# Attention scores per head on 64-row tiles instead of on zero-padded pairs and three float32r products

**Profiler page.** How to read it: one execution, slowest core, us unless ns; L and a number is a source line. 1 busy time by engine, 2 the same in 40 slices (tenths; PEclk the granted TensorE clock), 3 DMA queues, 4 the chain that set the end, 5 groups by cost and what they waited for, 6 DMA issues and landing times. The chain is left out here.

```text
span 2934.2 us, 77376 instructions
## 1 busy us (share of the span) xinstructions
PE 2868.0 (98%) x22096; PEld 2345.2 (80%) x22096; DVE 2021.9 (69%) x9789; ACT 2124.2 (72%) x8121; POOL 1326.2 (45%) x2155
## 2 busy tenths in 40 slices
PE   7699999999999999999999999999999999999997
PEld 5578888888888888888888888888888888888876
DVE  4476767767676777767677776767777676767764
ACT  2377777777777777777777777777777777777773
POOL 2344444444444444444444444444444444444441
PEclk9899999999999999999999999999999999999997
DMA  6400000100000010000000000010000010000000
GB/s 151 108 2 0 0 0 0 37 16 0 0 0 0 21 31 0 0 0 0 21 31 0 0 0 0 0 42 11 0 0 0 0 37 16 0 0 0 0 0 15
DMA packets 55345, 39.60 MB, mean 13 GB/s; under 512 B 20140, under 2 KB 49940, under 8 KB 55316
## 3 DMA queue, kind: packets, MB, share of 16 engines
q1 hardware_dynamic: 55236, 38.75, 4.7%
q10 hardware_dynamic: 80, 0.49, 0.1%
HBM read 31.89 MB, written 1.05 MB: 11 GB/s over the span
## 5 line engine op out<-in xcount | busy, mean ns | idle before, releaser
L1329 POOL TENSOR_TENSOR L_c_probs<-L_c_probs,L_c_part 128x480 f32<-128x480 f32 x384 | 378.9, 987 | 590.3 <-DVE L_c_part L1466 590.3
L1238 ACT ACTIVATE L_probs<-L_masked,L_least 128x128 f32<-128x128 f32 x1536 | 597.8, 390 | 58.0 <-DVE L_least L1446 49.5
L1238 ACT ACTIVATE L_c_probs<-L_c_masked,L_c_least 128x120 f32<-128x120 f32 x1536 | 583.1, 385 | 3.2 <-DVE L_c_least L1446 3.1
L1329 POOL TENSOR_TENSOR L_probs<-L_probs,L_part 128x512 f32<-128x512 f32 x384 | 399.1, 1039 | 291.7 <-DVE L_part L1466 291.7
L999 PE MATMUL bank<-L_kT,L_qT 128*128 128x256 f32 x1536 | 413.0, 391 | 3.9 <-DVE L_least L1446 3.8
L1446 DVE CUSTOM_DVE_ANT_0 L_masked<-bank,L_sa_mask_now 128x128 f32<-128x128 f32 x1536 | 352.0, 283 | 85.9 <-PE bank L999 83.5
L1446 DVE CUSTOM_DVE_ANT_0 L_c_masked<-bank,L_ca_mask_now 128x120 f32<-128x120 f32 x1536 | 337.4, 274 | 78.1 <-PE bank L1011 75.1
L1412 DVE COPY L_kT<-bank 64x512 f32<-64x512 f32 x384 | 264.5, 689 | 151.2 <-PE bank L966 145.1
L999 PEld LDWEIGHTS bank<-L_kT,L_qT 128*128 128x128 f32 x1536 | 262.1, 190 | 66.7 <-issue 39.5
L1238 ACT ACTIVATION_READ_ACCUMULATOR L_c_probs<-L_c_masked,L_c_least 128x1 f32 x1536 | 293.7, 191 | 0.0
L1238 ACT ACTIVATION_READ_ACCUMULATOR L_probs<-L_masked,L_least 128x1 f32 x1536 | 287.0, 187 | 0.0
(11 more groups left out here) (177 smaller groups left out, 6270.1 us busy)
## 6 DMA issues: line engine op xcount, KB each, us to landing
comb_q<-in_caqT SPq DMA_DIRECT2D x6, 512.0 KB, 4.9
comb_o<-in_L_xattn_ca_ow SPq DMA_DIRECT2D x6, 512.0 KB, 5.7
L_wk<-in_sa_k SPq DMA_DIRECT2D x6, 512.0 KB, 3.2
L_wq<-in_L_xattn_sa_q SPq DMA_DIRECT2D x6, 512.0 KB, 4.3
L_wv<-in_sa_v SPq DMA_DIRECT2D x6, 512.0 KB, 5.7
L_sa_wo<-in_L_xattn_sa_ow SPq DMA_DIRECT2D x6, 512.0 KB, 3.3
L_cq<-L_cq_all SPq DMA_DIRECT2D x6, 512.0 KB, 2.9
L_co<-L_co_all SPq DMA_DIRECT2D x6, 512.0 KB, 2.9
```

The costliest lines, as they stand in the source:

```text
L1238: last = nc.scalar.activation(probs[g % 2][:, j, :], masked[g % 2][:, j, :], ACT.Exp, bias=least[:, h:h + 1], scale=-1.0, accum_out=total[ ...
L1329: nc.gpsimd.tensor_tensor(probs[g % 2][:, :, :], probs[g % 2][:, :, :], bcast(part[:, g * GH:(g + 1) * GH], [S, GH, w]), ALU.mult).then_in ...
```

**Starting point.**

| what | before |
|---|---|
| time, median of 3 runs | 2940.33 us (2934.49 to 2940.45) |
| span of the profiled execution | 2934.2 us |
| TensorE busy (matmuls) | 2868.0 us, 98% |
| TensorE weight loads (overlap the matmuls) | 2345.2 us, 80% |
| ScalarE busy | 2124.2 us, 72% |
| VectorE busy | 2021.9 us, 69% |
| GpSimd busy | 1326.2 us, 45% |
| mean granted TensorE clock | 0.990 |

**Computes.**

```python
# L2: B=16 sequences, S=128 tokens, 120 context rows of 64 channels, H=16 heads of D=64, FF=512, L=6 layers
def _mha(s, t, kv_w, q_w, o_w, o_b, mask):
    kv = s @ kv_w
    k, v = jnp.split(kv, 2, axis=-1)
    q = t @ q_w
    k, v, q = (_heads(k), _heads(v), _heads(q))
    scores = jnp.einsum('bhqd,bhkd->bhqk', q, k) * D ** (-0.5)
    scores = jnp.where(mask[:, None] == 0, jnp.float32(-1000000000.0), scores)
    attn = jax.nn.softmax(scores, axis=-1)
    o = jnp.einsum('bhqk,bhkd->bhqd', attn, v)
    o = o.transpose(0, 2, 1, 3).reshape(t.shape[0], t.shape[1], H * D)
    return o @ o_w + o_b

def step(t, p):                       # one layer
    skv, sq, sow, sob, ckv, cq, cow, cob, w1, b1, w2, b2, pg, pb = p
    tn = _ln(t, norm_g, norm_b)
    t = _mha(tn, tn, skv, sq, sow, sob, tgt_mask) + t
    tn = _ln(t, norm_g, norm_b)
    t = _mha(src, tn, ckv, cq, cow, cob, src_mask) + t
    tn = _ln(t, pg, pb)
    t = t + (jax.nn.relu(tn @ w1 + b1) @ w2 + b2)
    return (t, None)
```

**Change tried.** Scores are made per head: the 64 rows of the head's half of the partitions hold queries and keys, and the two heads of a pair write to two banks. Eight heads form a group, so self and cross scores have two groups each instead of four, and all four groups of a batch use the same two banks one after another. Cross scores are one float32 product. The zero padding of keys, the high and low parts of context and cross queries, and the VectorE subtraction that makes the low parts are gone; the two copies of a key half become one copy. These two are the banks that self and cross scores had each for themselves. The order of TensorE's and VectorE's work in the loop's body is changed with it; ScalarE's and GpSimd's orders stay.

```diff
-        keys_high, keys_low = (buf(f"keys_{k}", [128, 2, SC], F32R) for k in ("high", "low"))
+        keys_now = buf("keys_now", [128, SC])
         ctx_vals = buf("ctx_vals", [SC, CD])
-        own_half = buf("own_half", [128, 2])
-
-        qT, kT = buf("qT", [128, NP, S]), buf("kT", [128, NP, 2, S])
+
+        qT, kT = buf("qT", [128, NP, S]), buf("kT", [128, NP, S])
         v = buf("v", [S, HD])
         oT, c_oT = buf("oT", [128, NP, S]), buf("c_oT", [128, NP, S])
-        cqT_high, cqT_low = (buf(f"cqT_{k}", [128, NP, S], F32R) for k in ("high", "low"))
+        cqT = buf("cqT", [128, NP, S])
...
-        sc_b, csc_b, pt_b, cpt_b, pv_b, cpv_b = banks[0:6]
+        s_b = banks[0:2]
+        pt_b, cpt_b, pv_b, cpv_b = banks[2:6]
...
+        score_users = (("sa0", (masked_done[1],), 1), ("sa1", (masked_done[3],), 1),
+                       ("ca0", (cmasked_done[1],), 0), ("ca1", (cmasked_done[3],), 0))
...
-                    def sa_scores(g):
-
-                        need(q_ready[g // 2], sa_now)
-                        need(k_ready[g // 2][0], sa_now)
-                        need(k_ready[g // 2][1], sa_now)
-                        need(masked_done[(g - 1) % NG], sa_now if g else sa_now - 1)
-                        for j in range(2):
-                            p = 2 * g + j
-                            last = nc.tensor.matmul(sc_b[:, j * 2 * S:(j + 1) * 2 * S], qT[:, p, :], kT[:, p, :, :],
-                                                    start=True, stop=True)
-                        last.then_inc(sc_done[g], 1)
-
-                    def ca_scores(g):
-                        need(cq_ready[g // 2], ca_now)
+                    def scores(i, keys, queries, w, done):
+
+                        for j in range(4):
+                            p = 4 * i + j
+                            for half in range(2):
+                                rows = slice(half * D, (half + 1) * D)
+                                last = nc.tensor.matmul(s_b[half][:, j * w:(j + 1) * w], queries[rows, p, :], keys(rows, p),
+                                                        start=True, stop=True)
+                        last.then_inc(done[i], 1)
+
+                    def sa_scores(i):
+
+                        need(q_ready[i], sa_now)
+                        need(k_ready[i], sa_now)
+                        free(score_users, f"sa{i}")
+                        scores(i, lambda rows, p: kT[rows, p, :], qT, S, sc_done)
+
+                    def ca_scores(i):
+                        need(cq_ready[i], ca_now)
                         need(keys_set, ca_now)
-                        need(cmasked_done[(g - 1) % NG], ca_now if g else ca_now - 1)
-                        for j in range(2):
-                            p = 2 * g + j
-                            parts = ((cqT_high, keys_high), (cqT_high, keys_low), (cqT_low, keys_high))
-                            for i, (q, k) in enumerate(parts):
-                                last = nc.tensor.matmul(csc_b[:, j * 2 * SC:(j + 1) * 2 * SC], q[:, p, :], k[:, :, :],
-                                                        start=(i == 0), stop=(i == 2))
-                        last.then_inc(csc_done[g], 1)
+                        free(score_users, f"ca{i}")
+                        scores(i, lambda rows, p: keys_now[rows, :], cqT, SC, csc_done)
...
                         turn(ca, ca_now, cpt_b, cpT_ready[NG - 1])
                     if run_ff:
                         ca_project()
-                    if run_sa:
-                        sa_scores(1)
                     if run_ca:
                         ca_query(0)
                         ca_query(1)
                     if run_sa:
-                        sa_scores(2)
+                        sa_scores(1)
                     if run_ff:
                         turn(ff, ff_now, cpv_b, coT_ready[NG - 1])
                     if run_sa:
                         sa_values(0)
+                    if run_ff:
+                        feed_up()
+                    if run_sa:
+                        sa_outputs(0)
+                        sa_values(1)
                     if run_ca:
                         ca_scores(0)
                     if run_ff:
-                        feed_up()
-                    if run_sa:
-                        sa_scores(3)
-                        sa_outputs(0)
-                        sa_values(1)
-                    if run_ca:
-                        ca_scores(1)
-                    if run_ff:
                         feed_down()
                     if run_sa:
                         sa_values(2)
                         sa_outputs(1)
-                    if run_ca:
-                        ca_scores(2)
                     if run_qkv:
                         turn(sa, qkv_now, pt_b, pT_ready[NG - 2])
                     if run_ca:
+                        ca_scores(1)
                         ca_values(0)
                     if run_sa:
                         sa_outputs(2)
@@ -1135,8 +1122,6 @@
                         sa_values(3)
                     if run_qkv:
                         key(0)
-                    if run_ca:
-                        ca_scores(3)
                     if run_sa:
                         sa_outputs(3)
                     if run_ca:
...
-                def take_key(i, half):
+                def take_key(i):
 
 
                     need(k_done[i], qkv_now)
-                    need(sc_done[2 * i + 1], qkv_now - 1)
-                    rows = slice(half * D, (half + 1) * D)
-                    copy(kT[rows, 4 * i:4 * i + 4, half, :], pj[i][rows, :].rearrange("p (c k) -> p c k", c=4)).then_inc(k_ready[i][half], 1)
+                    need(sc_done[i], qkv_now - 1)
+                    copy(kT[:, 4 * i:4 * i + 4, :], pj[i][:, :].rearrange("p (c k) -> p c k", c=4)).then_inc(k_ready[i], 1)
...
-                        held(csc_done[NG - 1], ca_now - 1)
-                        for keys, part in ((keys_high, ctxT), (keys_low, ctxT_low)):
-                            last = nc.gpsimd.tensor_tensor(keys[:, :, :], part[:, bass.ds((n - 1) % B, 1), :].to_broadcast([128, 2, SC]),
-                                                           bcast(own_half[:, :], [128, 2, SC]), ALU.mult)
-                        last.then_inc(keys_set, 1)
+                        held(csc_done[1], ca_now - 1)
+                        nc.gpsimd.tensor_copy(keys_now[:, :], rows_of((n - 1) % B, ctxT)).then_inc(keys_set, 1)
...
-                    def mask(g, now, done, bank, mask, mask_set, masked, least, exps, ready, w):
-
-                        held(done[g], now)
+                    def mask(g, now, done, mask, mask_set, masked, least, exps, ready, w):
+
+                        held(done[g // 2], now)
                         held(mask_set, now)
 
                         held(exps[(g - 2) % NG], now if g >= 2 else now - 1)
                         for j in range(GH):
                             h = g * GH + j
-                            last = nc.vector.tensor_tensor_reduce(out=masked[g % 2][:, j, :], in0=bank[:, j * w:(j + 1) * w], in1=mask[:, :],
+                            c = h // 2 % 4
+                            last = nc.vector.tensor_tensor_reduce(out=masked[g % 2][:, j, :], in0=s_b[h % 2][:, c * w:(c + 1) * w], in1=mask[:, :],
...
-                    def ca_query_low(i):
-
-                        need(cq_high_ready[i], ca_now)
-                        nc.vector.tensor_tensor(cqT_low[:, 4 * i:4 * i + 4, :], pj[i][:, :].rearrange("p (c q) -> p c q", c=4),
-                                                cqT_high[:, 4 * i:4 * i + 4, :].bitcast(F32), ALU.subtract).then_inc(cq_ready[i], 1)
...
                         sa_mask_(0)
                     if run_qkv:
                         centre(sa, qkv_now, (n + 1) % B)
+                    if run_sa:
+                        sa_mask_(1)
                     if run_ff:
                         add_out(ca, ff_now, (n - 2) % B, co_done, pj[1], ca_out)
                         stats(ff, ff_now, (n - 2) % B, ca_out)
                     if run_sa:
                         sa_over(0)
-                        sa_mask_(1)
                     if run_ff:
                         centre(ff, ff_now, (n - 2) % B)
                     if run_ca:
-                        ca_query_low(0)
-                    if run_sa:
+                        take_ca_query(1)
+                    if run_sa:
+                        sa_over(1)
                         sa_mask_(2)
-                        sa_over(1)
-                    if run_ca:
-                        take_ca_query(1)
-                        ca_mask_(0)
+                        sa_mask_(3)
                     if run_ff:
                         relu_up()
                     if run_sa:
                         sa_over(2)
                     if run_ca:
-                        ca_query_low(1)
-                    if run_sa:
-                        sa_mask_(3)
```

(110 more changed lines are left out.)

**Effect.** Slower: a run takes 17.9% more time than it did.

| | before | after |
|---|---|---|
| time, median | 2940.38 us | 3464.48 us (3459.01 to 3467.26) |
| ratio | | 1.179 (95% interval 1.177 to 1.181) |
| span of the profiled execution | 2934.2 us | 3464.9 us |
| TensorE busy | 98% | 87% |
| ScalarE, VectorE, GpSimd busy | 72%, 69%, 45% | 60%, 50%, 35% |

The kernel is 18% slower. VectorE lost 284 us of busy time and GpSimd 96 us, as the change meant, and neither made it quicker. TensorE, which showed no idle time in a batch before, now pauses, and its clock falls in every batch. Two lines of the page after: TensorE's busy tenths and granted clock in 40 slices.

The account below looks back on a forecast made before the run. TensorE, with no idle time in a 28.60 us batch, was taken to bound the kernel. Scores falling from 6.9 to 4.7 us save 2.2 us a batch, 210 us over 96 batches: 2940 - 210 = 2730 us, range 2640 to 2850.

Parts of the forecast that it names:

- 210 us saved on the scores: TensorE's self and cross scores: 6.9 us a batch fall to 4.7 us, saving 2.2 us over 96 batches.
- ScalarE's 6.9 us of free time a batch: ScalarE's slack, 28.60 - 21.66 us, of which the saving eats 2.2; hides most mask waiting, up to 0.5 us a batch allowed.
- The sum that gave 2730 us: Whole kernel: 2940 us less 210 us for scores; the allowed ScalarE loss of about 50 us isn't subtracted from the saving.
- at least 1.1 us: ScalarE before the first cross exponentials: idle for at least one mask of four heads, 4 x 274 ns.
- 74 ns: New score instructions on TensorE: priced like output products on 64-column halves, 64 x 74 ns = 4.7 us a batch.
- 55 ns beside a fixed cost of 0.15 us: Alternative score price with a tile-shape change cost: 4.1 us a batch, saving 2.8 us a batch (270 us).
- The strongest way to slower that was named: TensorE scores: non-overlapping row halves take 6.4 us, shared-bank waits 1.1 us a batch; 3000 us; slower in all 0.11.

**Why the prediction was wrong.**

The forecast was 2730 us (2640 to 2850), with 210 us saved on the scores; 3464 us were measured.

**Main cause: the order of work on ScalarE, left as it was, and on VectorE makes TensorE pause, and the clock falls in the wake of the pauses.** Three moves in those two queues, with the scores untouched, took the changed kernel from 3464 to 2956 us: 509 of the 524 us lost. They put ScalarE's copies of transposed probabilities (pT) and outputs ahead of its first cross exponentials, and VectorE's other copy of pT and its first cross reciprocal ahead of the last self reciprocal. Of the 509 us, 210 us are the clock: with TensorE's pauses filled by products that nobody reads, and nothing reordered, the kernel took 3255 us. The rest, 3255 - 2956 = 299 us or 3.1 us a batch, are the pauses themselves; in the batches looked at the two fell from 2.23 + 1.08 to 0.49 us.

**The step that failed: that ScalarE's 6.9 us of free time a batch would hide most of its wait for the first cross mask, so that at most 0.5 us a batch was lost.** The sum that gave 2730 us left out even that. The prediction found the place itself: ScalarE's first cross exponentials wait for a mask that VectorE makes late, and ScalarE idles for at least 1.1 us. In the trace after it idles 2.24 us there. (The mask was put down to the self reciprocal ahead of it; that was done at 1011.81, and the mask started at 1012.83 when TensorE's cross scores were ready.) But the wait was set against ScalarE's free time in a whole batch. What counts is what stands behind the wait in the queue: the copy of pT on which TensorE's next transposes wait, and the last self exponentials, on which VectorE's queue then holds the other copy. Slack later in the batch brings neither sooner. The cost was 5.3 us a batch instead of 0.5.

**The clock wasn't in the sum.** Before, in the batch looked at, TensorE has no idle time and a granted clock of 1.00. After, a pause from about 1013.8 to 1016.0 us is followed from 1016.8 by half clock (1.2 instead of 2.4 GHz) until about 1023.6, in which a cross score group takes 2.00 instead of 1.09 us. The Trainium skill (TensorE: Matmul & The Clock Gate, Part 1, "What's actually happening") calls the throttled clock the default state, which activity releases; the trace agrees, with 1.00 in the batch without pauses and 0.50 behind the pause here.

**The gain on the scores was right, its passing on wasn't.** Row halves do overlap: 16 instructions, the two halves in turns, take 1.09 us, 68 ns each, where 74 ns had been reckoned (or 55 ns beside a fixed cost of 0.15 us, which no run shows), and with the two halves issued one after the other 102 ns. So the scores of a batch, four groups at 1.09 us, fell from 6.9 to 4.4 us, 2.5 us saved where 2.2 had been forecast. The Trainium skill says the same (TensorE: Matmul & The Clock Gate, Part 3): a weight load overlaps a running matmul only where the row group differs; the 1.09 and 1.64 us of a group in turns and by halves agree.

The forecast took it that this saving would shorten the batch. Even with the order mended it doesn't, and 2956 us still lies above the range. With the three moves TensorE's batch is 28.77 us against 28.60. The scores save 2.5 us; 1.1 us are pauses still left (0.61 for the feed-forward normalisation, 0.49 for a copy), and the other TensorE steps are 28.77 - 1.1 - 4.4 = 23.3 us against 28.60 - 6.9 = 21.7 us. Part of these 1.6 us stand beside a change of tile shape: the feed-forward's first product takes 0.89 us ahead of a full-size product and 1.09 us ahead of one on 64-column halves, four transposes 0.41 us ahead of full-size cross scores and 0.58 us ahead of scores on row halves. In the kernel before, eight instructions of a query projection ahead of 64-column products took 1029.74 - 1028.76 = 0.98 us, so perhaps only half of the first difference goes with what follows. The Trainium skill (TensorEngine Tiling, Tiling Modes, "Key Properties") says that changing the tiling mode drains the engine; these tenths of a us fit that, but no run isolates them. Another part may be waits of weight loads, which the idle times of matmuls don't show: for ScalarE's copies the feed-forward's took 34.4 us in the whole run against 0.8 before, the output projection's 24.4 against 1.8. How the 1.6 us divide stays open.

**The rivals.** The strongest way to slower that was named, row halves that don't overlap and waits at the shared banks, isn't what happened: the halves overlap, and in the whole run TensorE waited 2.9 us for masks that freed a bank. The cross scores do come later (9.86 us after the first self scores, against 7.24 before), by their place in TensorE's new order, but with the three moves they come as late (9.85 us) and the kernel takes 2956 us. Not tried: cross scores in banks of their own, or earlier in TensorE's order.

**What to carry to other kernels.**

When work moves in one engine's queue, list for every other in-order queue what stands behind the instruction that now waits, and follow it to the bounding engine; a sum of slack doesn't answer this. Mend such blocks together: ScalarE's move alone gave nothing (3467 us), VectorE's copy alone 196 us, both 301 us, and all three 509 us. When TensorE has been running without a pause, price a pause at more than its length: here the clock took 210 us besides the 299 us of waiting.

**What the runs showed of the hardware.**

In the kernel after, the clock halved in every batch, 0.8 us behind a pause of 2.2 us and as long before the second pause, of 1.1 us, began; so the second wasn't needed for it. With the second pause cut to 0.3 us (VectorE's copy moved) the clock halved in some three batches of four, for 3.4 us instead of 6.8 in the batch looked at. With one pause of 2.0 us and one of 0.5 us (ScalarE's and VectorE's copies moved) it stayed at 1.00 in the batch looked at, and was 0.978 in the mean of that run. Seven products that nobody reads made the changed kernel 6% faster. And for two heads on 64-row halves in two banks, the order of issue alone was worth 1.09 against 1.64 us for 16 instructions.
